# Feed-forward bias as two more rows of a matrix product, and gelu over 512 columns at a time

## The diff under test

The bias b1 is appended to V1's stack as two rows (high and low part), and the stack of r gets two rows of ones to meet them, written once by VectorE. The gelu needs no per-partition bias then and takes a whole bank, 512 columns, in one instruction. In ScalarE's list, what was one chunk of group 1 ahead of two copies (`xT_hi_part(2)`, `(3)`) is now behind them.

```diff
-        v1_stack = sb("v1_stack", [R3, DFF], F32R)
+        v1_stack = sb("v1_stack", [RV, DFF], F32R)
...
-        r_stack = a_lo[0:R3, 4 * TG:6 * TG, :].rearrange("p (e t) d -> p e (t d)", e=2)
+        r_stack = a_lo[0:RV, 4 * TG:6 * TG, :].rearrange("p (e t) d -> p e (t d)", e=2)
...
-        r_mid, r_end = slice(RANK, 2 * RANK), slice(2 * RANK, R3)
+        r_mid, r_end = slice(RANK, 2 * RANK), slice(2 * RANK, R3 + 1)
...
                 if g == 0:
+                    pe.wait_ge(bias_rows_done, 1)
                     pe.wait_ge(pT_lo_done, 2 * NB - 1 + n)
                 elif g == 3:
                     pe.wait_ge(x1_done, NG + n)
                 else:
-                    pe.wait_ge(gelu_done, FC * (g - 1) + 2 * (n + 1))
+                    pe.wait_ge(gelu_done, 2 * (g - 1) + n + 1)
...
-                pe.wait_ge(gelu_done, FC * (g + 1))
+                pe.wait_ge(gelu_done, 2 * (g + 1))
...
-                act.activation(r_stack[:, g % 2, :], XT_BANKS[g][0:R3, GT:2 * GT], ACT.Copy).then_inc(r_hi_done, 1)
+                act.activation(r_stack[0:R3, g % 2, :], XT_BANKS[g][0:R3, GT:2 * GT], ACT.Copy).then_inc(r_hi_done, 1)
...
-            def gelu_chunk(g, c):
-                if c % 2 == 0:
-                    act.wait_ge(h_done, 2 * g + c // 2 + 1)
-                if c == 0:
-                    wait(act, s_done, g - 1)
-                act.activation(gelu[:, g % 2, c, :], H_BANKS[g][c // 2][:, (c % 2) * GT:(c % 2 + 1) * GT],
-                               ACT.Gelu_apprx_tanh, bias=col[:, B1 + c:B1 + c + 1]).then_inc(gelu_done, 1)
+            def gelu_half(g, n):
+                act.wait_ge(h_done, 2 * g + n + 1)
+                if n == 0:
+                    wait(act, s_done, g - 1)
+                act.activation(gelu[:, g % 2, 2 * n:2 * n + 2, :],
+                               H_BANKS[g][n][:, :].rearrange("p (c t) -> p c t", c=2),
+                               ACT.Gelu_apprx_tanh).then_inc(gelu_done, 1)
...
             load_gelu_table()
-            gelu_chunk(0, 0)
-            gelu_chunk(0, 1)
-            gelu_chunk(0, 2)
-            gelu_chunk(0, 3)
-            gelu_chunk(1, 0)
+            gelu_half(0, 0)
+            gelu_half(0, 1)
             xT_hi_part(2)
             xT_hi_part(3)
-            gelu_chunk(1, 1)
-            gelu_chunk(1, 2)
+            gelu_half(1, 0)
             r_hi_part(2)
             xT_hi_part(4)
-            gelu_chunk(1, 3)
+            gelu_half(1, 1)
             r_hi_part(3)
-            gelu_chunk(2, 0)
...
-            gelu_chunk(3, 3)
+            gelu_half(2, 0)
+            gelu_half(2, 1)
+            gelu_half(3, 0)
+            gelu_half(3, 1)
...
+            def bias_rows():
+
+                dve.wait_ge(t_out, NC * (NG - 1))
+                dve.memset(r_stack[R3:RV, :, :].bitcast(F32), 1.0).then_inc(bias_rows_done, 1)
...
             mask_half(14, 1)
+            bias_rows()
             add_attention(1)
             x1_statistics(1)
             max_half(14, 1)
...
-        "u1": np.tile(u1, (1, THIRDS)), "v1": np.tile(np.asarray(L0_ffn_V1), (THIRDS, 1)),
+        "u1": np.tile(u1, (1, THIRDS)), "v1": np.concatenate([np.asarray(L0_ffn_V1)] * THIRDS + [np.asarray(L0_ffn_b1).reshape(1, -1)] * 2),
```

More of the change, by code:

```diff
@@ L37 @@
 FIRST = 1
-GM, BM, GL, BL, G_XATTN, G_FFN, B1 = 0, 1, 2, 3, 4, 5, 6
+GM, BM, GL, BL, G_XATTN, G_FFN = 0, 1, 2, 3, 4, 5
 GAMMA, BETA, B2 = 0, 1, 2
@@ L69, in flamingo_gated_block @@
     DH = P // 2
-    R3, DFF = v1.shape
+    RV, DFF = v1.shape
+    R3 = RV - 2
     FC, RANK = u2.shape[1:]
@@ L142, in flamingo_gated_block @@
         rsum = sb("rsum", [P, 2, NC])
-        v1_sb = w_qk[0:R3, 1, 0:FC, :].rearrange("p c d -> p (c d)")
+        v1_sb = w_qk[0:RV, 1, 0:FC, :].rearrange("p c d -> p (c d)")
         gelu = w_qk[:, :, :, :].rearrange("p a (c t) d -> p a c (t d)", c=FC)
@@ L267, in flamingo_gated_block @@
         r_lo_done = sem("r_lo_done")
+        bias_rows_done = sem("bias_rows_done")
         h_done = sem("h_done")
@@ L1606 @@
     cols = np.concatenate([np.asarray(v).reshape(-1, P).T for v in (L0_xattn_gm, L0_xattn_bm, L0_xattn_gl, L0_xattn_bl)]
-                          + [down(g_xattn), down(g_ffn), np.asarray(L0_ffn_b1).reshape(-1, P).T], axis=1)
+                          + [down(g_xattn), down(g_ffn)], axis=1)
     rows = np.stack([np.concatenate([down(L0_xattn_gm, F), down(L0_xattn_gl, Q)]),
```

## The program it belongs to

```python
def attention(features, masks, latents, gm, bm, gl, bl, Wq, Wk, Wv, Wo):
    x, lat = layernorm(features, gm, bm), layernorm(latents, gl, bl)
    q = lat @ Wq                                    # 16 heads of 64
    kv_input = concatenate([x, lat], axis=1)        # 64 + 64 keys
    k, v = kv_input @ Wk, kv_input @ Wv
    return softmax(mask(q * SCALE @ k.T)) @ v @ Wo

def ffn(x, U1, V1, b1, U2, V2, b2):                 # 128 -> 32 -> 512 -> 32 -> 128
    H = gelu((x @ U1) @ V1 + b1)
    return (H @ U2) @ V2 + b2

# x is (128, 64, 128), the context (128, 64, 128)
x = x + tanh(g_xattn) * attention(context, mask, layernorm(x))
x = x + tanh(g_ffn) * ffn(layernorm(x))
```

## Where the time went without the edit

| | us |
|---|---|
| time, median of 3 runs (146.66 to 147.52) | 147.37 |
| the profiled execution | 146.89 |
| its span, slowest core (the cores: 144.0 to 145.1) | 145.1 |
| busy: TensorE matmul / ScalarE / VectorE / GpSimd | 138.2 / 114.5 / 106.4 / 68.3 |
| busy from 134.0 us to the end (11.1 us): TensorE matmul / VectorE / ScalarE | 6.13 / 4.53 / 3.95 |

### Profiler output for the unedited kernel

How to read it: one execution, slowest core, us unless ns; L and a number is a source line. 1 busy time by engine, 2 the same in 40 slices (tenths; PEclk the granted TensorE clock), 3 DMA queues, 4 the chain that set the end, 5 groups by cost and what they waited for, 6 DMA issues and landing times.

```text
span 145.1 us, 3137 instructions; the slowest of 8 cores (144.0 to 145.1 us)
## 1 busy us (share of the span) xinstructions
PE 138.2 (95%) x1069; PEld 123.3 (85%) x1069; DVE 106.4 (73%) x279; ACT 114.5 (79%) x400; POOL 68.3 (47%) x76
## 2 busy tenths in 40 slices
PE   6998999999999999999999999999999999999960
PEld 2377989989989999999999999999999999996630
DVE  1547799999898859678887587697979564656651
ACT  1256498999999999999999968968984893697820
POOL 1204144995802998849307995526333370143000
PEclk9999999999999999999999999999999999999997
DMA  3949900004000000000000000000000000000112
GB/s 84 249 138 315 273 10 5 5 0 145 0 0 0 5 0 2 0 5 0 0 5 0 2 2 2 5 0 0 0 5 0 0 0 5 2 0 0 36 37 76
DMA packets 3296, 5.11 MB, mean 35 GB/s; under 512 B 624, under 2 KB 1776, under 8 KB 3280
## 3 DMA queue, kind: packets, MB, share of 16 engines
q1 hardware_dynamic: 2768, 4.24, 10.0%
q10 hardware_dynamic: 512, 0.66, 1.5%
HBM read 4.38 MB, written 0.52 MB: 34 GB/s over the span
## 4 chain that ended last, share of the span: by engine, by line
PE 93%; DVE 2%; issue 1%; POOL 1%; ACT 0%; POOLq 0%; DVEq 0%
PE bank L376 20%; PE bank L317 15%; PE bank L319 14%; PE bank L318 14%; PE bank L421 10%; PE bank L459 5%; PE bank L557 5%; PE bank L324 2%; PE bank L529 2%; PE bank L339 1%; PE bank L515 1%; PE bank L502 1%; PE bank L410 1%; DVE a_lo L1060 1%; PE bank L477 1%
## 5 line engine op out<-in xcount | busy, mean ns | idle before, releaser
L789 ACT ACTIVATE probs<-bank,neg_max 128x128 f32<-128x128 f32 x128 | 46.2, 403 | 3.3 <-DVE neg_max L1085 3.3
L1428 POOL TENSOR_TENSOR probs<-probs,rsum 128x512 f32<-128x512 f32 x32 | 33.0, 1042 | 31.2 <-DVE rsum L1092 31.1
L376 PE MATMUL bank<-kvT,tT 128*128 128x128 f32 x256 | 33.7, 275 | 0.0
L376 PEld LDWEIGHTS bank<-kvT,tT 128*128 128x128 f32 x256 | 31.9, 191 | 2.1 <-ACT probs L789 0.7
L789 ACT ACTIVATION_READ_ACCUMULATOR probs<-bank,neg_max 128x1 f32 x128 | 31.0, 243 | 0.0
L1102 DVE TENSOR_TENSOR pt_lo<-bank,pt_hi 128x512 fp32r<-128x512 f32 x30 | 19.9, 683 | 4.0 <-ACT pt_hi L796 4.0
L1085 DVE TENSOR_REDUCE neg_max<-bank 128x4 f32<-128x512 f32 x32 | 21.9, 684 | 0.6
L770 ACT ACTIVATE tT<-bank 128x512 f32<-128x512 f32 x29 | 18.4, 634 | 3.9 <-PE bank L319 3.6
L796 ACT ACTIVATE pt_hi<-bank 128x512 fp32r<-128x512 f32 x30 | 17.7, 623 | 4.3 <-PE bank L421 3.0
L1080 DVE TENSOR_TENSOR bank<-bank,mask_add 128x256 f32<-128x256 f32 x32 | 13.7, 427 | 9.2 <-PE bank L376 8.9
L317 PE MATMUL bank<-latT_hi,a_hi 128*128 128x256 f32 x64 | 19.7, 308 | 0.4 <-DVE a_lo L1060 0.4
(11 more groups left out here) (104 smaller groups left out, 268.4 us busy)
## 6 DMA issues: line engine op xcount, KB each, us to landing
w_qk<-wkT SPq DMA_DIRECT2D x2, 256.0 KB, 4.4
w_qk<-wqT ACTq DMA_DIRECT2D x2, 256.0 KB, 5.6
w_vo<-wvT SPq DMA_DIRECT2D x1, 512.0 KB, 5.5
w_vo<-wo SPq DMA_DIRECT2D x1, 512.0 KB, 6.5
raw<-kv_in SPq DMA_DIRECT2D x1, 512.0 KB, 8.3
x<-x_in SPq DMA_DIRECT2D x1, 512.0 KB, 3.8
out<-raw SPq DMA_DIRECT2D x3, 128.0 KB, 1.8
raw<-kv_in SPq DMA_DIRECT2D x1, 256.0 KB, 3.9
```

The lines of the kernel that those rows point to most:

```text
L376: mm = pe.matmul(sc_bank[h][:, n * P:(n + 1) * P], tT[:, g % 2, k, 2 * c:2 * c + 2, :].rearrange("p h q -> p (h q)"), kvT[:, g % 2, k, :], ...
L789: mm = act.activation(probs[:, e, c, :], sc_bank[h][:, n * P:(n + 1) * P], ACT.Exp, bias=neg_max[:, e, c:c + 1], accum_out=sums[:, e, c:c ...
L1428: pool.tensor_tensor(v, v, rsum[:, s % 2, HB * h:HB * (h + 1)].unsqueeze(2).to_broadcast([P, HB, KV]), ALU.mult).then_inc(probs_done, 1)
```

## On the chip

Change in run time: +0.7%.

The changed kernel took 148.27 us where the kernel before took 146.98 us (medians of 21 runs each, taken in turn). The ratio is 1.007, with a 95% interval of 1.005 to 1.0091. The medians are over all runs, a few of them in a slower state of the chip; the ratios leave those out.

What follows compares the result with a forecast made beforehand. TensorE was taken to set the pace almost everywhere, with ScalarE's gelus beside it in the feed-forward tail. 147.37 us, less 0.05 for the gelus, plus 0 for the memset, gave 147.3 us, range 146.6 to 148.0.

Steps and rivals of the forecast that it cites:

- the gelus: End of the feed-forward tail on ScalarE: last gelus, merged to 512 columns, end 0.6 us earlier; 0 to 0.05 us gained.
- the rows: V1 product on TensorE (L502): two more contraction rows leave the number of columns streamed unchanged, so it costs the same.
- absorbed: VectorE near 109.01 us: the added memset, at most 0.4 to 0.7 us, disappears in a later 2.09 us wait for TensorE.
- a way to the other side: Memset delay reaches TensorE's queue and longer gelus hold up small copies: 0.7 + 0.9 us, 149.0 us; over 1% slower 0.07.

Runs made afterwards that it cites:

- the second profile: The changed kernel unaltered, run again on another chip against the kernel before: 148.24 against 147.19 us, ratio 1.0078 (1.0046 to 1.011).

## Review

### Why the prediction was wrong

The forecast was no change, 147.3 us, with 0.89 on "within 1%". The time did stay within 1%, but it was 148.27 us, 0.7% above the kernel before and outside the range of 146.6 to 148.0 us. The step that failed is the one that put the added memset at nothing because VectorE has idle time behind it; beside it, the sum had no term for the waits that the change adds to TensorE's list.

**Right: the gelus.** It said that merging them would end the last ones 0.6 us earlier and that next to nothing of this would reach the end, since the last U2 product also waits for the copy of the previous result out of its only bank. The last gelus ended 138.11 instead of 138.60 us on core 3, 0.72 us less after their start (2.31 instead of 3.03 us), and the distance from that start to the last U2 product was 3.23 us in both kernels. Its sizes were somewhat high: the 512-column gelu took 0.59 us (estimated 0.6 to 0.7) and two of them 1.08 us, so 0.49 us from start to start (estimated 0.6). The Trainium skill, page "ScalarE: Activation LUTs", section "Rules for kernel authors", budgets about 0.3 us for each ACTIVATE with its bias as a [128,1] operand, and about 0.83 ns per element more. For the old gelu of 256 columns, which has such a bias, this gives an estimate of 0.51 us, and the trace has 0.476 us; the new one of 512 columns has no such bias, so the two times together do not give the price of an element.

**Right: the rows.** It said that two more rows in the V1 product cost nothing. The product took 311 ns with 98 rows and 310 ns with 96 (means of 16). The larger load cost nothing that is measured either: with the inputs of the change alone in the old kernel the ratio was 0.9993 (0.9971 to 1.0015).

**Wrong: "absorbed" (0.3 us).** It said that the memset that writes the rows of ones delays a row maximum on VectorE, and that VectorE's next wait for TensorE takes this up. The size of the memset was right (0.48 us, and 0.16 us of issue ahead of it). The prediction followed its delay to an idle stretch of 2.09 us on VectorE and stopped there. The idle stretch lies behind pt_lo, the low part of the transposed probabilities, which stands in VectorE's list after that maximum and which TensorE waits for. Before, pt_lo ended at 110.88 us, 0.64 us ahead of the product at 111.52 us that depends on it. It came 0.69 us later after the change, and TensorE lost 0.3 us on core 3; the same wait of 0.5 us stood on all eight cores. With the memset moved behind pt_lo, into the idle stretch, this wait was gone on all cores and the earliest core of a run fell from 144.5 back to 144.1 us (medians). The prediction did name a way to the other side, 149.0 us with 0.07 on slower by over 1%: the delay reaches TensorE through the row maximum and the exponentials, and the longer gelus hold up the small copies between them. The delay did reach TensorE, but through pt_lo: no other wait of a weight load is recorded there between 100 and 128 us on core 3. And the copies between the gelus came after waits of 1.38, 0.61 and 0.52 us for TensorE and were not held up by a gelu.

**Left out: the end of the program (the rest: 0.4 us by the spans of the slowest cores, 0.8 us by the ratio 1.0078).** The prediction counted the memset as all that is added; the change also adds waits for the rows of ones to TensorE's list (2247 recorded instructions instead of 2246). TensorE's instructions arrive in transfers of 16 KB. In the two profiles of the changed kernel the ninth of them started within 0.5 us of the last store on 6 of 16 cores, and those cores needed 3.1 to 3.8 us instead of 2.4 to 2.9 us from the store before it to the end. The time is that of the slowest core, so one such core can be enough: in the second profile the two cores with it ended at 145.5 and 146.0 us, the other six by 145.3. The kernel before had this on one core, its slowest. The Trainium skill, page "Runtime: NRT & Kernel Launch", section "Instruction fetch mechanics", says that each engine is refilled in 16 KiB blocks and that crossing a block is mostly hidden. The traces agree on the size, and on the hiding for the eighth, which started at 122.3 us on core 3, where TensorE's weight loads have no wait. The ninth was not hidden at the last store: what was late there was not TensorE but the store, whose issue took 1.1 to 1.6 us instead of 0.43 us on five of these six cores.

**The main cause** is the place of the two helpers that the rows of ones need, the memset on VectorE and the waits for it on TensorE; it is not the gelu, the product or the data. With both moved and all the rest of the change in place, the loss of 0.7 to 0.8% is gone (0.9999). These are the four combinations, each as a ratio to the kernel before on the same chip (the one at the lower left on another chip than the others):

| | memset where the change put it | memset where VectorE is idle |
|---|---|---|
| TensorE waits for the rows of ones | 1.0078 (1.0046 to 1.011) | 1.0024 (0.9993 to 1.0056) |
| VectorE waits for them | 1.0021 (0.9981 to 1.0061) | 0.9999 (0.9976 to 1.0023) |

The upper left is the change itself, the lower right has all of its computation, and their intervals lie clear of each other. The other two lie between, each with an interval that holds 1, and their excesses (0.24 and 0.21%) add up to less than the 0.78% of the change, though the intervals are too wide to show that the two costs do not simply add. In the one profile of the kernel with the memset alone moved, the ninth transfer was off the last stores as well. The memset's 0.3 us is shown by traces and repair. By the runs' spans on one chip, the earliest core rose from 144.1 to 144.5 us with the change and the slowest from 145.4 to 146.2 us (medians). With TensorE's waits moved and the memset left, both rose by about 0.3 us (144.1 to 144.4 and 145.65 to 145.9 us), so a rise that all cores share is the memset. The 0.4 us that the slowest core rose beyond the earliest is where the late transfer would show. That this transfer is the rest is supported by its coincidence with the slow ends, but not isolated: no kernel was run that holds only the coincidence.

**What stays open** is what sets the moment of the ninth transfer. Where it came, it started either with 2234 to 2236 of TensorE's recorded instructions begun, 1.6 to 2.3 us ahead of the last store, or at the very end of the list (2245 to 2247), between 0.5 us ahead of that store and behind the end of the span. The length of TensorE's list does not explain it. The old kernel with one instruction more had the transfer behind the end on all cores (ratio 1.0015, 0.9993 to 1.0036, with 0.35 us more outside the slowest core's span). The fully repaired one, with a list as short as before, had it 1.6 to 2.3 us ahead of the last store on four cores, where it did no harm, and behind the end on the other four.

### What to carry to other kernels

An added instruction on an engine with idle time delays what stands behind it in that engine's list, up to the next idle stretch; look at every consumer in between, each with its own slack, and not only at the first one. Put it inside the idle stretch: here the same memset made TensorE lose 0.3 us ahead of it, and there was no such wait with the memset in it. And a shorter series of instructions on an engine off the path was worth nothing here (0.72 us less of gelus at the end, ratio 0.9999 with both helpers moved), while the waits and constants that made it possible did stand on the path.

### What was not expected of the hardware

- A store's issue took 1.1 to 1.6 us instead of 0.43 us when a 16 KB instruction transfer had started 0.3 to 0.5 us ahead of it (6 cores), and the span ended 0.7 to 1.4 us later.
- A memset of only two partitions took as long as one of 128 partitions, 485 ns for 512 elements in each, and stood 0.16 us at issue before it. The Trainium skill, page "VectorE: DVE Perf Modes", section "Zero memsets can be issued as uint32 (trn2)", says that a memset takes one cycle per element whatever the type. The trace agrees on the type, as the one of 128 partitions is in bf16 and the other in fp32:

```profile
L1188 DVE MEMSET tT<- 128x512 bf16 x1 | 0.5, 485 | 0.9 <-PEq L1630 0.9
L1156 DVE MEMSET a_lo<- 2x512 f32 x1 | 0.5, 485 | 0.2 <-issue 0.2
```

- Waits of TensorE for the load of Wo of 0.3 to 3.4 us on single cores, on other cores from profile to profile. With equal code the cores of a run end 1.3 us apart (144.1 and 145.4 us, medians of the earliest and the slowest in the kernel before), so a cost that hits only some cores can set the time, if one of them is among the last.
